# The first chunk of a pairwise-product network done in two passes of 256 rows

## The edit

The first chunk becomes two passes: all steps for its rows 0 to 255, then all for its rows 256 to 511. Each lookup fetches for one pass (four indirect DMAs for a field pair), a transpose turns 256 rows, and matmuls and sums of near steps have 256 columns. Two near steps of the same k, where two are left, form one unit: they take the two halves of one bank pair, and one product of 128x1024 serves both; a step that is left alone has a product of 128x512. Far steps keep their size, and go to the pass of their rows. The weights of the near and far steps are loaded once for each pass. Among the far sums, VectorE takes those with k up to 8 in the first pass alone, and one for every second group of four units; ScalarE takes the others. The other three chunks keep their sizes and order. Removed lines of the last three functions are left out below, since they stand in the listing above.

```diff
+HALF = B // 2
+def _first_chunk():
+    out = []
+    for half in range(2):
+        for k in range(KP):
+            near, steps = [], [r for r in range(NR) if STEPS[r][0] == k]
+            while steps:
+                two = len(steps) > 1 and STEPS[steps[1]][1] is not None and steps[1] % 32 != 0
+                near.append(tuple(steps[:1 + two]))
+                del steps[:1 + two]
+            far = [b for b in range(NB) if FAR[b][0] == k and FAR[b][1] // 2 == half]
+            items = [((j + 0.5) / len(near), ("near", (half, unit))) for j, unit in enumerate(near)]
+            items += [((j + 0.4) / len(far), ("far", b)) for j, b in enumerate(far)]
+            out += [item for _, item in sorted(items)]
+    return out
+def _later_chunk():
+    out, near = [], 0
     far_at = {6 + b * 180 // NB: b for b in range(NB)}
-    for n in range(NS):
+    for n in range(NR + NB):
         if n in far_at:
-            spread.append(("far", far_at[n]))
+            out.append(("far", far_at[n]))
         else:
-            spread.append(("near", near))
+            out.append(("near", (None, (near,))))
             near += 1
-    return [first] + [spread] * (CHUNKS - 1)
-ORDER = _orders()
-NEAR_AT = [{r: n for n, (kind, r) in enumerate(order) if kind == "near"} for order in ORDER]
+    return out
+ORDER = [_first_chunk()] + [_later_chunk()] * (CHUNKS - 1)
+NS = [len(order) for order in ORDER]
+STEPS_BEFORE = [sum(NS[:c]) for c in range(CHUNKS + 1)]
+UNITS = [[what for kind, what in order if kind == "near"] for order in ORDER]
+UNITS_BEFORE = [sum(len(units) for units in UNITS[:c]) for c in range(CHUNKS + 1)]
+NEAR_AT = [[n for n, (kind, _) in enumerate(order) if kind == "near"] for order in ORDER]
 FAR_AT = [{b: n for n, (kind, b) in enumerate(order) if kind == "far"} for order in ORDER]
+FAR_ORDER = [[b for kind, b in order if kind == "far"] for order in ORDER]
+PASSES = CHUNKS + 1
+def pass_of(c, half):
+    return half if c == 0 else c + 1
+def columns(half):
+    return slice(0, B) if half is None else slice(half * HALF, (half + 1) * HALF)
...
+def _groups(units):
+    ends = [j + 1 for j, (half, steps) in enumerate(units) if steps[-1] % (ZT // 2) == ZT // 2 - 1 or steps[-1] == NR - 1]
+    out, first = [], 0
+    while first < len(units):
+        end = min([first + GROUP] + [e for e in ends if e > first])
+        out.append((first, end))
+        first = end
+    return out
+GROUPS = [_groups(units) for units in UNITS]
...
 VECTOR_AT = {}
 for _c in range(CHUNKS):
-    for _b, (_k, _t) in enumerate(FAR):
-        if _k <= 8 if _c == 0 else _b < 7:
+    for _i, _b in enumerate(FAR_ORDER[_c]):
+        _k, _t = FAR[_b]
+        if _k <= 8 and _t < 2 if _c == 0 else _i < 7:
             VECTOR_AT[_c, _b] = FAR_AT[_c][_b] + 2
-    for _first, _end in GROUPS[1::2]:
+    for _first, _end in GROUPS[_c][1::2]:
         _n = due(_c, _end - 1)
-        _made = [_b for _b in range(NB) if FAR_AT[_c][_b] <= _n - 2 and (_c, _b) not in VECTOR_AT]
-        if _made and FAR_AT[_c][_made[-1]] > _n - 6:
+        _made = [_b for _b in FAR_ORDER[_c] if FAR_AT[_c][_b] <= _n - 2 and (_c, _b) not in VECTOR_AT]
+        if _n < NS[_c] and _made and FAR_AT[_c][_made[-1]] > _n - 6:
             VECTOR_AT[_c, _made[-1]] = _n
...
+def _turned():
+    out = {}
+    for half in range(2):
+        first = [min(n for n, (kind, what) in enumerate(ORDER[0]) if
+                     (kind == "near" and what[0] == half and k in (STEPS[what[1][0]][0], STEPS[what[1][0]][1])) or
+                     (kind == "far" and FAR[what][0] == k and FAR[what][1] // 2 == half)) for k in range(KP)]
+        start = half * NS[0] // 2
+        for k in range(KP):
+            if half == 0:
+                n = max(0, first[k] - (2 if k < 10 else 5))
+            else:
+                n = start - 10 + 3 * k if k < 8 else start + 14 + 9 * (k - 8) // 4
+                n = min(n, first[k] - 2)
+            out.setdefault((0, n), []).append((0, half, k))
+    for k in range(TWICE):
+        out.setdefault((0, NS[0] // 2 + 44 + 7 * k), []).append((1, None, k))
+    for c in range(1, CHUNKS):
+        for k in range(TWICE, KP):
+            out.setdefault((c, 4 + 5 * (k - TWICE) if k < 13 else 32 + 8 * (k - 13)), []).append((c, None, k))
+        if c + 1 < CHUNKS:
+            for k in range(TWICE):
+                out.setdefault((c, 100 + 10 * k), []).append((c + 1, None, k))
+    return out
+TURNED = _turned()
...
+                for t in range(ROWT) if half is None else range(2 * half, 2 * half + 2):
+                    at = t if c > 0 or k < NEAR else 2 * (s % 2) + t % 2
                     for h in range(2):
...
             pool.wait_ge(ids_in, 16)
-            for c in range(CHUNKS):
-                if c == 1:
-                    pool.wait_ge(more_ids_in, 16)
+            for half in range(2):
                 for k in range(KP):
-                    lookup(c, k)
+                    lookup(0, half, k)
+            pool.wait_ge(more_ids_in, 16)
+            for c in range(1, CHUNKS):
+                for k in range(KP):
+                    lookup(c, None, k)
...
+            def near_product(c, n, half, steps):
+                count = UNITS_BEFORE[c] + NEAR_AT[c].index(n)
+                k, m = STEPS[steps[0]]
                 if count >= R_SLOTS:
                     dve.wait_ge(summed, count - R_SLOTS + 1)
                 if m is None:
...
+                    dve.wait_ge(own_ready, 1 + OWN.index((c, half, k // 4, n)))
+                dve.wait_ge(t_ready, STEPS_BEFORE[c] + n + 1)
                 at = q_place(c, k)
...
+                out, t = product[:, count % R_SLOTS, :, :], t_ps[:, SLOT_OF[c, n] % T_SLOTS, :, :]
+                if half is not None and len(steps) == 1:
+                    out, t = out[:, :, 0:HALF], t[:, :, 0:HALF]
+                elif half is not None:
+                    out = out.rearrange("p h (s b) -> p (h s) b", b=HALF)
+                    t = t.rearrange("p h (s b) -> p (h s) b", b=HALF)
+                if m is None:
+                    by = own_q[:, :, columns(half)]
+                elif len(steps) == 1:
+                    by = q[:, at:at + 1, columns(half)].to_broadcast([P, 2, B if half is None else HALF])
+                else:
+                    by = q[:, at:at + 1, columns(half)].to_broadcast([P, 4, HALF])
+                nc.vector.tensor_tensor(out, t, by, ALU.mult).then_inc(product_ready, 1)
...
+            def multiply_near(c, n, half, steps):
                 wait_slot(SLOT_OF[c, n])
...
+                over, width = pass_of(c, half), B if half is None else HALF
+                for i, r in enumerate(steps):
+                    k, m = STEPS[r]
+                    use = over * NW + r // PER_GRAN
+                    if r % PER_GRAN == 0:
+                        pe.wait_ge(w_in[use % W_SLOTS], 16 * (use // W_SLOTS + 1))
+                    if r == 0 or STEPS[r - 1][0] != k:
+                        pe.wait_ge(q_ready, turn_count(c, half, k) + 1)
+                    out = t_ps[:, SLOT_OF[c, n] % T_SLOTS, :, i * width:(i + 1) * width]
+                    col = r % PER_GRAN * P
+                    ws = w[:, use % W_SLOTS, col:col + P]
+                    if m is None:
+                        x = [q[:, q_place(c, k - 3 + a), columns(half)] for a in range(4)]
+                        nc.tensor.matmul(out[0:64, 0, :], ws[0:64, 0:64], x[0][0:64], start=True, stop=True)
+                        nc.tensor.matmul(out[64:128, 0, :], ws[0:64, 64:128], x[1][0:64], start=True, stop=True)
+                        nc.tensor.matmul(out[0:64, 1, :], ws[64:128, 0:64], x[2][64:128], start=True, stop=True)
+                        last = nc.tensor.matmul(out[64:128, 1, :], ws[64:128, 64:128], x[3][64:128],
+                                                start=True, stop=True)
+                    else:
+                        x = q[:, q_place(c, m), columns(half)]
+                        nc.tensor.matmul(out[:, 0, :], ws[0:64, :], x[0:64], start=True, stop=True)
+                        last = nc.tensor.matmul(out[:, 1, :], ws[64:128, :], x[64:128], start=True, stop=True)
                 last.then_inc(t_ready, 1)
...
             def sum_features(c, first, end):
...
+                for j in range(first, end):
+                    pe.wait_ge(product_ready, STEPS_BEFORE[c] + NEAR_AT[c][j] + 1)
+                    half, steps = UNITS[c][j]
+                    over, width = pass_of(c, half), B if half is None else HALF
+                    for i, r in enumerate(steps):
+                        for h in range(2):
+                            blk, grp, s = z_place(2 * r + h)
+                            if 2 * r + h == blk * ZT and over + blk > 0:
+                                pe.wait_ge(z_ready, over * NZ + blk)
+                            in_group = min(ZT, 2 * NR - blk * ZT) // (3 if blk == NZ - 1 else 4)
+                            tile = product[:, (UNITS_BEFORE[c] + j) % R_SLOTS, h, i * width:(i + 1) * width]
```

(171 more changed lines are left out.)

62 lines of the change are left out of this document (20 added, 42 removed).

## The program it belongs to

```python
e = jnp.stack([tbl_0[ids[:, 0]], ..., tbl_39[ids[:, 39]]], axis=1)        # 2048 x 40 x 64, float32
# for each of the 780 pairs i < j of the 40 fields, with a 64 x 64 matrix param[:, pair, :] of its own
z = einsum('bie,fie,bif->bi', e[:, row], param, e[:, col])                 # 2048 x 780
h = jnp.concatenate([z, dense_ctx], axis=1)                                # 2048 x 796
h = jnp.maximum(h @ W_top1 + b_top1, 0.0)                                  # 512
h = jnp.maximum(h @ W_top2 + b_top2, 0.0)                                  # 256
y = h @ W_top3                                                             # 2048 x 1
```

## The kernel as it stood

| what | value |
|---|---|
| time, median of 3 runs | 1259.05 us (1258.57 to 1259.16) |
| the profiled execution | 1258.27 us, its span 1256.5 us |
| TensorE busy | 1182.4 us, 94% of the span |
| VectorE busy | 996.7 us, 79% |
| ScalarE busy | 763.5 us, 61% |
| GpSimd busy | 604.7 us, 48% |

### Its profile

How to read it: one execution, slowest core, us unless ns; L and a number is a source line. 1 busy time by engine, 2 the same in 40 slices (tenths; PEclk the granted TensorE clock), 3 DMA queues, 4 the chain that set the end, 5 groups by cost and what they waited for, 6 DMA issues and landing times.

```text
span 1256.5 us, 20582 instructions
## 1 busy us (share of the span) xinstructions
PE 1182.4 (94%) x6000; PEld 411.1 (33%) x6000; DVE 996.7 (79%) x874; ACT 763.5 (61%) x5493; POOL 604.7 (48%) x646
## 2 busy tenths in 40 slices
PE   0577999999999999999999999999999999999998
PEld 0222333333333333333333333333334333333333
DVE  0299999998827999999945999999971999999970
ACT  0101985545712898988622598989821489888841
POOL 7777777777726777525224777715422620000000
PEclk9889999999999999999999999999999999999999
DMA  7122333232312333212211333322211221111000
GB/s 218 26 68 60 78 78 78 69 77 69 88 29 57 78 78 77 68 47 68 76 29 41 78 78 77 78 56 68 71 51 26 57 62 51 51 59 52 18 2 2
DMA packets 42944, 78.41 MB, mean 62 GB/s; under 512 B 15168, under 2 KB 15184, under 8 KB 42640
## 3 DMA queue, kind: packets, MB, share of 16 engines
q1 hardware_dynamic: 22320, 56.08, 15.0%
q0 software_dynamic: 20480, 21.01, 8.4%
q10 hardware_dynamic: 32, 0.01, 0.0%
HBM read 76.65 MB, written 0.01 MB: 61 GB/s over the span
## 4 chain that ended last, share of the span: by engine, by line
PE 87%; POOL 4%; issue 4%; DVE 4%; DMA 1%; SPq 1%; ACT 0%; DVEq 0%
PE t_ps L555 36%; PE z_ps L581 18%; PE t_ps L569 17%; PE t_ps L618 7%; PE x_ps L532 3%; POOL near_rows L338 2%; PE t_ps L631 2%; DVE far_product L492 2%; POOL rows L342 2%; PE t_ps L548 1%; DVE product L477 1%; PE t_ps L556 1%; DVE zb L501 1%; SPq L297 1%; PE t_ps L570 0%
## 5 line engine op out<-in xcount | busy, mean ns | idle before, releaser
L477 DVE TENSOR_TENSOR product<-t_ps,q 128x1024 f32<-128x1024 f32 x504 | 597.6, 1217 | 135.5 <-PE t_ps L556 134.8
L381 ACT ACTIVATE far_product<-far_product 128x64 f32<-128x64 f32 x2640 | 631.9, 242 | 112.1 <-DVE far_product L492 110.3
L342 POOL DMA_INDIRECT rows<-tbl,ids_sb x512 | 483.1, 944 | 370.4 <-PE x_ps L532 220.4
L555 PE MATMUL t_ps<-q,w 64*128 64x512 f32 x1008 | 520.3, 620 | 11.7 <-DVE far_product L492 6.7
L556 PE MATMUL t_ps<-q,w 64*128 64x512 f32 x1008 | 521.9, 621 | 0.0
L381 ACT ACTIVATION_READ_ACCUMULATOR far_product<-far_product 128x1 f32 x2640 | 497.0, 188 | 0.0
L492 DVE TENSOR_TENSOR far_product<-t_ps,near_rows 128x1024 f32<-128x1024 f32 x256 | 310.9, 1215 | 78.3 <-PE t_ps L570 78.3
L569 PE MATMUL t_ps<-wf,q 64*128 64x512 f32 x512 | 273.8, 616 | 7.3 <-DVE far_product L492 3.7
L570 PE MATMUL t_ps<-wf,q 64*128 64x512 f32 x512 | 274.5, 618 | 0.0
L555 PEld LDWEIGHTS t_ps<-q,w 64*128 64x128 f32 x1008 | 166.9, 187 | 305.4 <-issue 162.9
L581 PE MATMUL z_ps<-product,ones 128*32 128x512 f32 x2096 | 254.8, 599 | 0.0
(11 more groups left out here) (39 smaller groups left out, 304.8 us busy)
## 6 DMA issues: line engine op xcount, KB each, us to landing
w<-w_steps SPq DMA_DIRECT2D x68, 512.0 KB, 3.6
wf<-w_far SPq DMA_DIRECT2D x64, 256.0 KB
rows<-tbl,ids_sb POOLq DMA_INDIRECT x512
near_rows<-tbl,ids_sb POOLq DMA_INDIRECT x128
w_sb<-w SPq DMA_DIRECT2D x1, 1792.0 KB, 12.2
z_pack<-h SPq DMA_DIRECT2D x48, 8.0 KB
z_pack<-dense_t SPq DMA_DIRECT2D x4, 128.0 KB, 7.3
w_sb<-w SPq DMA_DIRECT2D x1, 512.0 KB, 12.5
```

The costliest lines, as they stand in the source:

```text
L342: nc.gpsimd.indirect_dma_start(rows[:, s, t, h * E:(h + 1) * E], None, tables[f], bass.IndirectOffsetOnAxis(idx, axis=0)).then_inc(rows_in ...
L381: last = nc.scalar.activation(products[:, j, :], products[:, j, :], ACT.Copy, accum_out=sums[:, j:j + 1])
L477: nc.vector.tensor_tensor(product[:, count % R_SLOTS, :, :], t_ps[:, SLOT_OF[c, n] % T_SLOTS, :, :], by, ALU.mult)\
L555: nc.tensor.matmul(out[:, 0, :], ws[0:64, :], x[0:64], start=True, stop=True)
```

## A guess before measuring

The prediction took TensorE to bound the kernel, 99% busy from 125 us on, and summed 1259 - 26 (ramp) + 19 (split) + 2 (far sums) = 1254 us, 8 in 10 between 1237 and 1274 us.

## Timing with the edit

Run time stayed within half a per cent, down by 0.18%.

The changed kernel takes 1255.39 us (median of 11 runs, 1255.25 to 1259.42), against 1258.77 us for the kernel before: a ratio of 0.9982, 95% interval 0.9974 to 0.999. The gain is real and small: 3.4 us between the medians (0.27%), somewhat less by the ratio, as four of the 11 runs took 1256.8 us or more. The profiled execution took 1255.38 us, its span is 1253.6 us against 1256.5.

What follows compares the result with a forecast made beforehand.

Steps and rivals of the forecast that it cites:

- The gain of the ramp: Up to 125 us, half the rows need half the lookups and work: TensorE's 59.2 us of idle time gives 26 us gain.
- 7 us that stay: At the kernel's start, the ids and the way of a first lookup: some 7 us of idle time that halving leaves.
- The cost of the split: First chunk: 524 records of sums and about 544 of near steps, split to 256 columns, 18 ns more each: 19 us.
- The price of the far sums: Second pass: ten far sums with k up to 8 on ScalarE, 4.2 us each, 42 us, mostly hidden: 2 us counted.
- Its strongest way to the slower side: Halved near steps: weight loads not hidden, 0.2 us more for each of some 125 units: 1279 us; slower overall 0.34.

## Looking back

### Why the forecast time held, and two of its terms did not

The main cause of the measured outcome, a gain of only 3.4 us: TensorE's idle time in the first 125 us fell from 59.2 to 32.9 us, mostly since half the lookups now suffice for each start (its waits for lookups fell from 47.3 to 28.8 us), and more than half of that was given back 60 us later, from 188 to 250 us, where the second pass leaves most of its first far sums to ScalarE. There TensorE is idle for 14.8 us, against 0.1 us before, and another 9.3 us went into busy time. With every second far sum of k up to 10 in that pass given to VectorE the kernel took 1240.5 us, 14.9 us less, with 3.6 us of idle time in that stretch.

**The gain of the ramp was sized right.** The forecast let TensorE's idle time in the ramp, 59.2 us less 7 us that stay, shrink to half, which is 26 us less; up to 125 us it fell by 26.3 us. Most of it are shorter waits for lookups, which fell by 18.5 us over the first 340 us. That the lookups lie on the path was shown by undoing a part of the change: with the lookups of the first four field pairs fetched for all 512 rows again the kernel took 1278.3 us, 23.0 us more than the changed one, for 16 lookups of 0.94 us, which are 15 us. In the first 125 us TensorE was idle for 18.4 us more, and over the whole kernel it worked for 6.9 us longer on the same matmuls, with a granted clock of 0.78 from 31 to 62 us. The Trainium skill, "TensorE: Matmul & The Clock Gate", section "What's actually happening", says that the throttled clock is the default and that activity releases it; the trace agrees, with 0.50 from 50 to 60 us behind five microseconds in which TensorE worked for 0.4, and 0.97 from 60 to 65 us behind five in which it worked throughout.

**The cost of the split was mis-sized.** The forecast drew a line through a record's busy time at 512 and at 128 columns (122 and 44 ns) and charged 18 ns for each of some 1068 extra records, 19 us. Splitting the near matmuls and sums of the second chunk of the kernel before, where TensorE is the limit, moved the time from 1258.0 to 1258.8 us, within what can be told apart (ratio 1.0006, 0.9997 to 1.0016): at most about 2 us for 1028 extra records, not 18 ns each. The point at 128 columns belonged to a small last layer, in short runs that stand alone, so its fixed part may have been that of starting and ending a run; that it isn't that of a record is what the split chunk shows. The Trainium skill, "TensorE: Matmul & The Clock Gate", section "Back-to-back issue gap", says that a stream's spacing is set by the weight loads and the matmuls together; at 256 columns these traces show no such price, as the weight loads were busy for 146.7 instead of 85.3 us in 251 us and the work took as long.

What TensorE does pay for in the changed kernel is 9.3 us of busy time. The width of the matmuls alone isn't it, as the kernel with the split second chunk was busy for 1182.2 us, the kernel before for 1182.4. Three groups of records grew most. The first chunk's turns come as 40 instead of 20; over the kernel their records (of table rows) rose from 42.8 to 45.8 us of busy time. Its split sums take 68.1 us, against 63.8 us for the same number in the split second chunk: thirty units of the changed first chunk hold a single step, so that sums come in odd groups, and a group of 28 records takes 1.85 us, as long as one of 32 (1.86 us). Its split near matmuls take 136.2 us, against 130.2 us. These rows overlap in time, so they can't be added up, and none of them was tried by itself. Whether the stall added to it by way of the clock stays open: the granted clock was 0.92 from 188 to 250 us; with every second early far sum on VectorE it was 1.00 there and the busy time 1189.3 us, but with all of them on VectorE it was 1.00 as well and the busy time 1191.4 us.

**The price of the far sums was mis-sized the other way.** The forecast saw that ten early far sums of the second pass go to ScalarE at about 4 us each, 42 us against 20 us of TensorE's work, and then counted 2 us, on the ground that work in flight and the overlap of the passes hide most of the rest. It was nine sums at 3.83 us, as the kernel's own rule gave the tenth to VectorE, and still TensorE's idle time grew by 14.7 us: most of the surplus wasn't hidden. From 188 to 250 us ScalarE was busy for 58.9 of 62 us, 52.4 of them on these and later far sums. VectorE at times waited for one of the three buffers of far products to come free (4.2 us in two waits), and the copies of q that feed TensorE's next turns stood in line behind far sums on ScalarE: in the chain of waits one begins at 187.95 us, just when the far sum that began at 184.02 us ends. With the turns set further apart and the far sums left where they were the kernel took 1250.9 us: some 4.5 us of the loss come from how densely the turns ask for copies, and ScalarE's sums still made 79% of the chain of waits there. With all the sums of k up to 8 on VectorE it took 1249.2 us, as VectorE became the limit first and ScalarE met four later sums in a row after that.

So 26 - 19 - 2 came close to 26.3 - 9.3 - 14.7: that the forecast of 1254 us was near the 1255.4 us measured is luck, as a cost put some 10 us too high and one put some 13 us too low cancelled. Its strongest way to the slower side, weight loads that matmuls of half the width can't hide, at 1279 us, didn't show in the split chunk.

### What to carry to other kernels

Halving the first piece of this pipelined kernel took 26.3 of 59.2 us off the idle time in the ramp, and that part could be read beforehand off the idle time of the limiting engine. But every rule that shares work between engines by position (the first so many here, the rest there) has to be made anew for the second half: compare, for each stretch, the work that each engine gets with the work that the limiting engine has to cover it. The surplus here was not hidden, since short operations that the limiting engine needs stood behind it on the same engine.

### What the runs showed of the hardware

- A float32 matmul of 512 columns costs the same in one piece or as two of 256 columns with twice the weight loads, here with matmuls of 64 rows that alternate between two row groups and sums that alternate between four column groups: 1258.75 against 1258.02 us with a whole chunk of them split.
- A far sum (16 sums over 64 elements for each of 128 partitions) takes 3.83 us on ScalarE as 16 accumulations, and 1.21 us on VectorE as one reduction. On its own that speaks for VectorE; with VectorE busy for 58 of 62 us, the split between both was the fastest tried.
- Waiting cost more than the wait: with 18.4 us of added idle time in the ramp came 6.9 us of added busy time for the same matmuls, and the granted clock was 0.50 from 50 to 60 us, behind a gap. The share of the clock in the 6.9 us wasn't tried apart.
